# Routing rows to experts: a table of slots filled by scatter, or node numbers found by a product and rows gathered

## The chip, the cores and the metric

One core of a Trainium2 chip runs the whole kernel. A core has five engines that work side by side and wait for each other through semaphores: TensorE (PE, matrix products), VectorE (DVE), ScalarE (ACT), GpSimd (POOL) and SyncE (SP), which here issues transfers. Working memory is SBUF, 128 partitions wide; products land in PSUM (`ps`); large arrays lie in HBM. The metric is the time of one execution on the device in microseconds (us). TensorE's clock has two levels, 1.2 and 2.4 GHz; the profile shows what was granted as 0.50 and 1.00.

## The reference, cut to what matters

A graph network over 6250 nodes, a first mixture of experts, an attention layer and a second mixture of experts are computed one after the other. The change is in the last, which gives each node to one of 8 experts with room for C = 977 nodes:

```python
logits = x @ gate_w + gate_b
probs = softmax(logits); idx = argmax(probs); prb = probs[idx]
one_hot = one_hot(idx, E)
pos = (cumsum(one_hot, axis=0) * one_hot).sum(-1) - 1      # place of the node in its expert
kept = pos < C
buf = zeros((E, C, D)).at[idx, where(kept, pos, C)].set(x, mode='drop')
hmid = relu(einsum('ecd,edf->ecf', buf, w1) + b1)           # D = 256, 1024 hidden
ybuf = einsum('ecf,efd->ecd', hmid, w2) + b2
y = nan_to_num(ybuf[idx, min(pos, C - 1)] * (prb * kept))
out = x_before_norm + y                                     # x above is the layer norm of it
```

## The kernel before, in words

Rows of 256 values stand 128 to a tile, node n in partition n mod 128 of tile n div 128: 49 tiles, the last with 106 nodes. Each stage of the kernel is a block in which every engine has its own list of instructions in written order; a barrier of all engines ends it. There is no scheduler: the order in the code is the order on the engine.

*Attention* (`attend`) runs over the 49 tiles. GpSimd gathers two sets of rows for each tile, VectorE adds the result into `m.x`, TensorE and ScalarE make the gate's logits, and SP stores the finished rows to `out`, four tiles at a time (L2267), and waits for these stores at the end of the stage.

*Slots* (`assign_slots`). VectorE takes the largest logit of each node, a one-hot of the expert, and by two products and a running sum over tiles the place in the expert (L2459). The place gives `to`, the row of the slot table in which the node belongs; a node beyond the capacity gets a row number out of bounds. Nearly all steps wait for the one before them. `m.extra` holds four numbers for each node: gate weight, scale and shift of the layer norm, node number.

*Dispatch* (`dispatch`). VectorE and ScalarE copy each tile of `m.x` and its four numbers into a ring of 14 rows of 260 values; GpSimd scatters each to the table `slots` in HBM (L2520). SP loads the first expert's weights meanwhile. The table was filled with zeros at the start of the kernel (L252, L254), so that unused slots hold nothing.

*Experts* (`expert_slots`). One expert after the other, each as two halves of four tiles of 128 slots (the second half begins a little early, so that 977 slots make eight whole tiles; the repeated slots are written only once). SP loads the rows of an expert from `slots` (L2595), ScalarE rescales them (L2669), TensorE turns them (L2615), and the products run in three f32 parts of a high and a low half: up to 1024 hidden values in eight blocks, and down again, four blocks behind. ScalarE takes each block with bias and Relu (L2699) and rounds it (L2704); VectorE makes the low part (L2791). After a half, VectorE adds the bias (L2752), GpSimd multiplies by the gate's weight (L2835) and clears the buffer of the result (L2840), VectorE removes what isn't finite (L2760 to L2780), and GpSimd adds the old row (L2849) and scatters the row to `out` (L2852). This work on one half lies beside the products of the next. The buffers of rows are three experts deep (`ROW_BUFFERS`), and lie in the memory of `m.x`.

The functions that the diff touches, with the profile's line numbers:

## Time and profile before

| what | us |
|---|---|
| runs shown, median (lowest to highest) | 2762.51 (2762.14 to 2766.76) |
| the profiled execution, its own time | 2763.72 |
| its span, first to last instruction | 2762.0 |
| PE, DVE, ACT, POOL busy in the span | 2306.8, 1567.8, 1046.1, 1435.4 |
| slot stage, from the profile's order of time | 2266.6 to 2286.07 |
| dispatch stage | 2286.07 to 2356.93 |
| expert stage up to its first product | 2356.93 to 2368.84 |
| first to last product of the experts | 2368.84 to 2738.48 |

The busy times are sums over the whole kernel; the stages differ, and each has to be read by itself. Slice by slice the page shows it (a digit is a tenth, 40 slices of 69 us each; the dispatch stage lies in the slices 34 and 35 from the left):

```profile
PE   6726999999976999999799997699967440799996
DVE  7797999999882111111111145455577872477776
ACT  6144555555530001011000002445547541566663
POOL 0066777777605767767376660000051746266666
```

### The profile page before, as it was taken

How to read it: one execution, taken by the hardware profiler on the slowest of the kernel's cores; microseconds unless marked ns; L12 is line 12 of the kernel's file. 1: busy time of each engine (PE TensorE's matmuls, PEld its weight loads, DVE VectorE, ACT ScalarE, POOL GpSimd, SP SyncE). 2: the span in 40 equal slices, each digit the busy share in tenths (PEclk: the TensorE clock that was granted, in tenths of full speed). 3: DMA queues.
4: the chain of work that ended last, by engine and by line, in shares of the span. 5: the costliest groups of instructions: out<-in, count | busy, mean ns of one | idle time of the engine just before them, and what ended most of it. 6: DMA issues, size and time to landing. Idle time of an engine off the chain costs nothing. (4 is left out here: it accounts for less than half of the span.)

```text
span 2762.0 us, 41892 instructions
## 1 busy us (share of the span) xinstructions
PE 2306.8 (84%) x14224; PEld 1641.1 (59%) x14224; DVE 1567.8 (57%) x2963; ACT 1046.1 (38%) x2502; POOL 1435.4 (52%) x1573
## 2 busy tenths in 40 slices
PE   6726999999976999999799997699967440799996
PEld 5714666666753555555445442699954440699996
DVE  7797999999882111111111145455577872477776
ACT  6144555555530001011000002445547541566663
POOL 0066777777605767767376660000051746266666
PEclk9998999999997999999899998899989555899998
DMA  7046888898736666666498960100003321231310
GB/s 237 12 154 244 303 292 315 308 314 296 260 110 228 214 206 202 207 197 195 145 303 294 298 216 9 39 0 0 0 26 87 107 75 55 80 111 55 97 34 3
DMA packets 241309, 436.87 MB, mean 158 GB/s; under 512 B 40982, under 2 KB 202024, under 8 KB 235895
## 3 DMA queue, kind: packets, MB, share of 16 engines
q1 hardware_dynamic: 179448, 241.32, 26.9%
q0 software_dynamic: 54688, 128.21, 14.6%
q10 hardware_dynamic: 7008, 65.21, 6.2%
q8 instruction: 95, 1.56, 0.2%
q14 instruction: 70, 0.57, 0.1%
HBM read 330.07 MB, written 116.37 MB: 162 GB/s over the span
## 5 line engine op out<-in xcount | busy, mean ns | idle before, releaser
L861 POOL DMA_INDIRECT e_row_ring<-table,row_source x620 | 592.6, 956 | 268.4 <-issue 226.1
L1416 POOL DMA_INDIRECT e_row_ring<-table,row_source x360 | 344.3, 957 | 230.9 <-issue 191.1
L965 PE MATMUL ps<-e_counts,x 128*128 128x512 f16 (+1 forms) x1372 | 400.5, 374 | 12.0 <-DMA e_counts<-counts 11.5
L1538 PE MATMUL ps<-e_counts,x 128*128 128x512 f16 (+1 forms) x1568 | 390.8, 374 | 18.6 <-DMA e_counts<-counts 16.8
L805 ACT CAST e_staging<-ps 128x392 f16<-128x392 f32 x640 | 307.8, 487 | 248.4 <-PE ps L956 224.5
L899 DVE TENSOR_TENSOR e_hot_hi<-digits,ps 128x1568 f16<-128x1568 f16 x160 | 284.6, 1779 | 0.0
L956 PEld LDWEIGHTS ps<-e_hot_hi,e_hot_lo 128*128 128x128 f16 x1280 | 178.8, 146 | 139.2 <-ACT e_staging L805 26.0
L965 PE MATMUL ps<-e_counts,agg 128*128 128x512 f16 x980 | 236.1, 382 | 15.3 <-DMA e_counts<-counts 15.3
L956 PE MATMUL ps<-e_hot_hi,e_hot_lo 128*128 128x196 f16 x1280 | 218.5, 257 | 21.3 <-DVE e_hot_hi L899 15.4
L1538 PEld LDWEIGHTS ps<-e_counts,x 128*128 128x128 f16 x1568 | 152.9, 98 | 134.3 <-DMA e_counts<-counts 17.2
L896 DVE TENSOR_TENSOR e_hot_lo<-digits,ps 128x1024 f16<-128x1024 f16 x160 | 194.6, 1216 | 51.8 <-PE ps L956 50.6
L1000 PE MATMUL ps<-e_row_ring,e_row_hot 128*128 128x256 f16 (+1 forms) x1240 | 210.2, 262 | 8.2 <-DMA e_row_ring<-table,row_source 8.2
L886 DVE TENSOR_TENSOR e_row_hot<-row_place,ps 128x1280 f16<-128x1280 f16 x62 | 91.7, 1482 | 211.7 <-PE ps L1000 211.5
L2080 POOL TENSOR_TENSOR x<-x,beta 128x256 f32 (+1 forms) x49 | 41.9, 894 | 314.1 <-POOLq L75 314.1
L1448 DVE TENSOR_TENSOR e_row_hot<-row_place,ps 128x1280 f16<-128x1280 f16 x36 | 53.4, 1487 | 266.5 <-PE ps L1566 256.6
L1000 PEld LDWEIGHTS ps<-e_row_ring,e_row_hot 128*128 128x128 f16 x1240 | 119.5, 99 | 77.7 <-DMA e_row_ring<-table,row_source 10.3
L1878 PE MATMUL ps<-exp_w_hi,exp_hid_lo 128*128 128x256 f32 x512 | 143.3, 280 | 0.0
L965 PEld LDWEIGHTS ps<-e_counts,x 128*128 128x128 f16 x1372 | 130.1, 98 | 22.0 <-DMA e_counts<-counts 11.9
L1878 PE MATMUL ps<-exp_w_hi,exp_hid_hi 128*128 128x256 f32 x512 | 142.7, 279 | 0.0
L1878 PE MATMUL ps<-exp_w_lo,exp_hid_hi 128*128 128x256 f32 x512 | 142.6, 278 | 0.0
L965 PEld LDWEIGHTS ps<-e_counts,agg 128*128 128x128 f16 x980 | 88.7, 98 | 89.5 <-DMA e_counts<-counts 16.4
L1566 PE MATMUL ps<-e_row_ring,e_row_hot 128*128 128x256 f16 x720 | 137.4, 273 | 1.0 <-DMA e_row_ring<-table,row_source 1.0
(426 smaller groups left out, 5045.7 us busy)
## 6 DMA issues: line engine op xcount, KB each, us to landing
e_counts<-counts SPq DMA_DIRECT2D x161, 896.0 KB
counts<-e_staging ACTq DMA_DIRECT2D x40, 1568.0 KB
exp_w<-in_ffn_w SPq DMA_DIRECT2D x16, 1024.0 KB
e_row_ring<-table,row_source POOLq DMA_INDIRECT x980
table<-x SPq DMA_DIRECT2D x98, 128.0 KB, 1.9
e_counts<-counts SPq DMA_DIRECT2D x14, 672.0 KB
x<-slots SPq DMA_DIRECT2D x64, 130.0 KB, 5.1
heads_table<-proj_out SPq DMA_DIRECT2D x49, 130.0 KB, 2.6
```

Source lines behind the costliest of these rows:

```text
L805: nc.scalar.copy(staging[:, t % STAGING, :, at * cell:(at + 1) * cell] .rearrange("p h (g d) -> p h g d", g=2), pair_ps(n).rearrange("p (g ...
L861: nc.gpsimd.indirect_dma_start(out=row_ring[:, x % (row_groups * G), :], out_offset=None, in_=table[:, :], in_offset=bass.IndirectOffsetOn ...
L886: nc.vector.tensor_tensor(row_hot[:, n % 2, :, :], m.row_place[:, listed(n // 2), first:first + half_tile].unsqueeze(2) .to_broadcast([P, ...
L896: nc.vector.tensor_tensor(hot_lo[:, i % HOT_SETS, :, :], m.digits[:, 0, at].unsqueeze(1).to_broadcast([P, P, HOT_SET]), scale_ps(P).unsque ...
L899: nc.vector.tensor_tensor(hot_hi[:, i % HOT_SETS, :, :], m.digits[:, 1, at].unsqueeze(2).to_broadcast([P, HOT_SET, W]), scale_ps(W).unsque ...
L956: mm = nc.tensor.matmul(pair_ps(n)[:, side * W:(side + 1) * W], hot_lo[:, i % HOT_SETS, :, j], hot_hi[:, i % HOT_SETS, j, :], start=True, ...
L965: mm = nc.tensor.matmul(block_ps(b, k), own[:, h, half_of(k, half)], ring[:, n % S, 0:tiles_of(b), h % L, :], start=(h == 0 and half == 0) ...
L1000: mm = nc.tensor.matmul(row_ps(i), row_hot[:, x // half_tile % 2, c % half_tile, :], row_ring[:, x % (row_groups * G), half * width:(half ...
L1416: nc.gpsimd.indirect_dma_start(out=row_ring[:, x % (row_groups * G), :], out_offset=None, in_=table[:, :], in_offset=bass.IndirectOffsetOn ...
L1538: mm = nc.tensor.matmul(block_ps(b, k), m.h[:, h, half_of(k, half)], ring[:, n % S, 0:tiles_of(b), h % L, :], start=(h == 0 and half == 0) ...
L1566: mm = nc.tensor.matmul(row_ps(), row_hot[:, x // half_tile % 2, c % half_tile, :], row_ring[:, x % (row_groups * G), half * D:(half + 1) ...
L1878: last = nc.tensor.matmul(out, left[i], right[j], start=start and n == 0, stop=stop and n == 2, skip_group_check=True)
```

## The change

Nothing is sent to a slot table any more; the map from node to slot is turned round. A slot number is split into a tile of slots (64 of them, eight for each expert) and a partition in it (`at`). For each of the 49 tiles of nodes, ScalarE makes a one-hot of `at` over 128 columns, as Relu(1 - (i - at)^2), the squares tile by tile, the Relu for seven tiles at once; VectorE makes a one-hot of the slot tile over 64, times the four numbers of the node (256 columns); TensorE adds up the 49 products of the two in one bank of PSUM. What comes out is, for each slot, the four numbers of its node, zero where there is none. Two lists follow from the node number: `home`, where results go, and `fetch`, which row to gather; a slot without a node has a `home` out of bounds and fetches row 6271, the table's last. The rows come from `rows_table`, a second copy of what the attention stage stores, since `out` is written by the experts. GpSimd gathers them, two experts ahead. The scaling by the gate's weight moves from GpSimd to ScalarE. The zeroing of the table, the dispatch stage and its ring fall away; the first expert's weights load in the slot stage.

```diff
@@ attend, SyncE @@
+                sp.dma_start(rows_table[t * P:(t + 4) * P, :].rearrange("(t p) d -> p t d", p=P), m.x[:, t:t + 4, :])\
+                    .then_inc(rows_stored, 16)
...
-            sp.wait_ge(rows_stored, 16 * (m.full_tiles // 4 + 1))
...
+            sp.dma_start(rows_table[m.full_tiles * P:m.tiles * P, :], m.x[:, m.full_tiles, :]).then_inc(rows_stored, 16)
+            sp.wait_ge(rows_stored, 32 * (m.full_tiles // 4 + 1))
@@ assign_slots, ScalarE @@
+            act.wait_ge(at_masked, 1)
+            for g in range(T // G):
+                for t in range(g * G, (g + 1) * G):
+                    nc.scalar.activation(hot_at[:, t, :], m.iota[:], ACT.Square, bias=minus_at[:, t:t + 1])\
+                        .then_inc(squared, 1)
+                act.wait_ge(squared, (g + 1) * G)
+                nc.scalar.activation(hot_at[:, g * G:(g + 1) * G, :], hot_at[:, g * G:(g + 1) * G, :], ACT.Relu,
+                                     bias=m.ones[:, 0:1], scale=-1.0).then_inc(hot_at_made, 1)
@@ assign_slots, TensorE @@
+            for t in range(T):
+                if t % G == 0:
+                    pe.wait_ge(hot_at_made, t // G + 1)
+                pe.wait_ge(hot_tile_made, t + 1)
+                last = nc.tensor.matmul(slot_ps(), hot_at[:, t, :], hot_tile[:, t, :, :].rearrange("p s w -> p (s w)"),
+                                        start=(t == 0), stop=(t == T - 1), skip_group_check=True)
+            last.then_inc(inverted, 1)
@@ assign_slots, VectorE @@
+            link(nc.vector.tensor_scalar(second[:], place[:], float(fresh[TE // 2]), None, ALU.is_ge))
+            link(nc.vector.scalar_tensor_tensor(within[:], second[:], -float(middle), place[:], ALU.mult, ALU.add))
...
+            nc.vector.scalar_tensor_tensor(minus_at[:], at[:], -1.0, kept_f[:], ALU.mult, ALU.add).then_inc(at_ready, 1)
+            link(nc.vector.tensor_scalar(code[:], code[:], -float(TE), float(E * TE), ALU.mult, ALU.add))
+            link(nc.vector.tensor_tensor(tile[:], tile[:], code[:], ALU.add))
+            for t in range(T):
+                nc.vector.scalar_tensor_tensor(hot_tile[:, t, :, :], tile_id[:].unsqueeze(2).to_broadcast([P, E * TE, EXTRA]),
+                                               tile[:, t:t + 1],
+                                               m.extra[:, t, :].unsqueeze(1).to_broadcast([P, E * TE, EXTRA]),
+                                               ALU.is_equal, ALU.mult).then_inc(hot_tile_made, 1)
+
+            dve.wait_ge(inverted, 1)
+            nc.vector.tensor_copy(m.slot_extra[:].rearrange("p s w -> p (s w)"), slot_ps())
+            link(nc.vector.tensor_scalar(slot_f[:], slot_ps().rearrange("p (s w) -> p s w", w=EXTRA)[:, :, 3],
+                                         float(NO_NODE), None, ALU.add))
+            nc.vector.tensor_copy(m.home[:], slot_f[:])
+            nc.vector.tensor_scalar(m.fetch[:], slot_f[:], float(T * P - 1), None, ALU.min)
@@ dispatch @@
-def dispatch(nc, m, a, slots):
@@ expert_slots, SyncE @@
-                for i in range(TE):
-                    if e >= ROW_BUFFERS:
-                        sp.wait_ge(home_added, (e - ROW_BUFFERS) * TE + i + 1)
-                    sp.dma_start(rows[:, e % ROW_BUFFERS, i, :], slots[e * C + starts[i]:e * C + starts[i] + P, :])\
-                        .then_inc(rows_landed[e % ROW_BUFFERS][i], 16)
@@ expert_slots, ScalarE @@
+            def scale(k, i):
+                n = k * T + i
+                act.wait_ge(biased, n + 1)
+                nc.scalar.activation(y[:, i, :], y[:, i, :], ACT.Identity, scale=m.slot_extra[:, n, 0:1]).then_inc(scaled, 1)
...
+                        if (h or not first) and f < T:
+                            scale(e * 2 + h - 1, f)
@@ expert_slots, GpSimd @@
+            def fetch(e, i):
...
+                if e >= ROW_BUFFERS:
+                    pool.wait_ge(home_added, (e - ROW_BUFFERS) * TE + i + 1)
+                    nc.gpsimd.nop(nofuse=True)
+                nc.gpsimd.indirect_dma_start(
+                    out=rows[:, b, i, :], out_offset=None, in_=rows_table[:, :],
+                    in_offset=bass.IndirectOffsetOnAxis(ap=m.fetch[:, e * TE + i:e * TE + i + 1], axis=0))\
+                    .then_inc(rows_landed[b][i], 16)
...
+            for e in range(ROW_BUFFERS - 1):
+                for i in range(TE):
+                    fetch(e, i)
             for e in range(E):
-                find_home(e)
                 for h in range(2):
-                    scale(e, h)
+                    clear(e, h)
+                    if e + ROW_BUFFERS - 1 < E:
+                        for i in range(h * T, (h + 1) * T):
+                            fetch(e + ROW_BUFFERS - 1, i)
                     send_home(e, h)
```

How this stands on the engines. GpSimd before, from the dispatch stage (`slots` is the table, `exp_y` the expert's result, `exp_res` the row to send):

```order
189 L2520 DMA slots<-disp_ring,to 7816x260 x49
190 L72 UNCONDITIONAL_BRANCH
191 L74 ISA
192 L2820 UNCONDITIONAL_BRANCH
193 L2857 MEMSET exp_skipped 128x8
194 L2861 AFFINE_SELECT exp_skipped<-exp_skipped 128x1 x2
195 L2827 TENSOR_TENSOR exp_home_f<-x,exp_skipped 128x8
196 L2829 CAST exp_home<-exp_home_f 128x8
197 L2835 TENSOR_SCALAR exp_y<-exp_y,x 128x256
198 L2840 MEMSET exp_res 128x256
```

GpSimd after, from the last instruction of the slot stage to the first addition of the expert stage:

```order
186 L2417 AFFINE_SELECT slot_minus_at<-slot_minus_at 128x1
187 L72 UNCONDITIONAL_BRANCH
188 L74 ISA
189 L2828 UNCONDITIONAL_BRANCH
190 L2835 DMA x<-rows_table,fetch 128x256 x16
191 L2846 MEMSET exp_res 128x256 x4
192 L2835 DMA x<-rows_table,fetch 128x256 x4
193 L2854 TENSOR_TENSOR exp_res<-exp_res,x 128x256
194 L2857 DMA out<-exp_res,home 6250x256
```

The 49 scatters are gone, and sixteen gathers stand ahead of everything in the expert stage; the scaling is gone from this engine, and four gathers stand between the clearing and the sending of each half.

ScalarE before, from the slot stage through dispatch:

```order
887 L2406 ACT_TABLE_LOAD
888 L2406 ACTIVATE slot_low<-slot_low 128x392
889 L72 UNCONDITIONAL_BRANCH
890 L2506 UNCONDITIONAL_BRANCH
891 L2511 COPY disp_ring<-extra 128x4 x49
892 L72 UNCONDITIONAL_BRANCH
893 L2662 UNCONDITIONAL_BRANCH
894 L2669 ACTIVATE x<-x 128x256 x2
```

ScalarE after, the same place (the pair of squares and Relu stands seven times):

```order
887 L2424 ACT_TABLE_LOAD
888 L2424 ACTIVATE slot_low<-slot_low 128x392
889 L2428 ACTIVATE slot_hot_at<-iota,slot_minus_at 128x128 x7
890 L2431 ACTIVATE slot_hot_at<-slot_hot_at,ones 128x896
891 L2428 ACTIVATE slot_hot_at<-iota,slot_minus_at 128x128 x7
892 L2431 ACTIVATE slot_hot_at<-slot_hot_at,ones 128x896
893 L2428 ACTIVATE slot_hot_at<-iota,slot_minus_at 128x128 x7
894 L2431 ACTIVATE slot_hot_at<-slot_hot_at,ones 128x896
```

The 49 short copies of dispatch have given way to 49 squares and seven Relus, with no table load among them, and they stand inside the slot stage, ahead of its barrier.

ScalarE after, further on, where the second half of the first expert begins (`exp_hid` is a hidden block):

```order
943 L2703 ACTIVATE exp_hid<-ps,exp_b 128x512
944 L2708 CAST exp_hid_hi<-exp_hid 128x512
945 L2668 ACTIVATE x<-x,slot_extra 128x256
946 L2703 ACTIVATE exp_hid<-ps,exp_b 128x466
947 L2708 CAST exp_hid_hi<-exp_hid 128x466
948 L2674 ACTIVATE exp_y<-exp_y,slot_extra 128x256
949 L2678 CAST exp_cols_hi<-ps 128x2x128
950 L2703 ACTIVATE exp_hid<-ps,exp_b 128x466
951 L2708 CAST exp_hid_hi<-exp_hid 128x466
```

The scaling of `exp_y` now stands between the rounding of a hidden block and the next work of this engine, where before the rounding of the turned columns followed at once.

## Rows read from the trace of the kernel before

**Rows 1.** Table of stages: us, each engine's busy time (instructions), clock, DMA share, GB/s.

```profile
2286.07:2356.93 70.86, 0.00 (x0) 0.00 (x0) 13.48 (x49) 8.20 (x49) 48.45 (x49) 0.50 0.17 54
...
2368.84:2738.48 369.64, 366.29 (x2416) 335.96 (x2416) 269.81 (x575) 230.23 (x398) 227.00 (x254) 0.99 0.20 65
```

**Rows 2.** Order of time, GpSimd: start us, us, what; last scatter, first instruction of the expert stage.

```profile
2349.42 0.98 POOL L2520 DMA_INDIRECT slots<-disp_ring,to  x1 [0.30 <-issue]
2356.94 0.10 POOL L2857 MEMSET exp_skipped<- 128x8 f32 x1 [6.54 <-POOLq L75]
```

**Rows 3.** Order of time, VectorE, slot stage.

```profile
2283.72 0.19 DVE L2459 TENSOR_SCALAR slot_place<-slot_place 128x49 f32<-128x49 f32 x1
...
2284.64 0.21 DVE L2464 TENSOR_TENSOR slot_to<-slot_first,slot_place 128x49 f32<-128x49 f32 x1
```

**Rows 4.** Order of time, VectorE, attention stage: one tile.

```profile
2226.57 0.48 DVE L2343 SCALAR_TENSOR_TENSOR x<-att_head_sum,att_inv,x 128x256 f32 x1
2226.97 0.16 DVE L2314 TENSOR_TENSOR att_flat<-att_left,att_rows 128x4 f32<-128x4 f32 x1
...
2228.91 0.48 DVE L2343 SCALAR_TENSOR_TENSOR x<-att_head_sum,att_inv,x 128x256 f32 x1
```

**Rows 5.** Order of time, ScalarE: bias of 256, copy of 256, cast of 1024.

```profile
2259.46 0.51 ACT L2246 ACTIVATE att_off_mean<-x,att_minus_mean 128x256 f32<-128x256 f32 x1 [0.21 <-DVE att_minus_mean L2356]
2259.87 0.35 ACT L2253 COPY att_cols<-ps 128x256 f32<-128x256 f32 x1
...
2366.38 1.05 ACT L2682 CAST exp_w_hi<-exp_w 128x1024 fp32r<-128x1024 f32 x1
```

**Rows 6.** Order of time, TensorE, projection: records at the low and the high clock.

```profile
2053.41 1.97 PE L2190 MATMUL ps<-proj_w,proj_cols 128*128 128x264 f32 x4
...
2119.23 2.84 PE L2190 MATMUL ps<-proj_w,proj_cols 128*128 128x264 f32 x12
```

**Rows 7.** Table of stages, other stretches: attention, before and after the clock rises.

```profile
2200.00:2262.00 62.00, 34.36 (x157) 32.20 (x157) 54.67 (x222) 33.93 (x158) 40.39 (x42) 0.50 0.33 98
2366.00:2373.00 7.00, 4.32 (x11) 3.32 (x11) 5.22 (x6) 5.27 (x7) 0.00 (x0) 0.51 0.30 97
2373.00:2380.00 7.00, 7.00 (x38) 5.93 (x37) 2.77 (x4) 6.73 (x13) 0.00 (x0) 1.00 1.00 327
```

**Rows 8.** Order of time, VectorE, attention: the wait behind a store.

```profile
2149.04 0.16 DVE L2314 TENSOR_TENSOR att_flat<-att_left,att_rows 128x4 f32<-128x4 f32 x1 [1.55 <-DMA att_left<-left_table,att_src_col]
```

**Rows 9.** Groups of instructions, attention stage: xcount, busy us, mean ns, idle before, releasers.

```profile
L2303 POOL DMA_INDIRECT att_left<-left_table,att_src_col x49 | 46.3, 945 | 14.9 <-issue 14.6 <-ACT att_dst_col L2233 0.3
```

**Rows 10.** One tile's instructions, attention rows: landing after the issue.

```profile
DMA to landing us min/median/max: 2.8/2.9/3.4
```

**Rows 11.** Order of time, ScalarE and TensorE, start of the expert stage.

```profile
2364.79 0.60 ACT L2669 ACTIVATE x<-x 128x256 f32<-128x256 f32 x1
...
2368.84 0.77 PE L1878 MATMUL ps<-exp_cols_hi,exp_w_lo 128*128 128x512 f32 x1 [2.68 <-DVE exp_w_lo L2737]
```

**Rows 12.** Groups of instructions, expert stage, GpSimd.

```profile
L2835 POOL TENSOR_SCALAR exp_y<-exp_y,x 128x256 f32<-128x256 f32 x64 | 80.9, 1263 | 45.4 <-DVE exp_y L2752 45.4
L2852 POOL DMA_INDIRECT out<-exp_res,exp_home x64 | 74.8, 1169 | 51.1 <-POOL exp_res L2849 47.9 <-DVE exp_res L2780 2.4 <-DMA out<-exp_res,exp_home 0.8
```

**Rows 13.** Order of time, VectorE: last low part of a half, bias after it.

```profile
2480.64 0.68 DVE L2791 TENSOR_TENSOR exp_hid_lo<-exp_hid,exp_hid_hi 128x512 fp32r<-128x512 f32 x1
...
2485.91 1.42 DVE L2752 TENSOR_TENSOR exp_y<-ps,exp_b 128x256 f32<-128x256 f32 x4 [3.63 <-PE ps L1878]
```

**Rows 14.** Who waited for whom, expert stage: us, times, longest.

```profile
PE ps L2615 <- DVE exp_cols_lo L2731: 3.3, 7, 0.5
```

**Rows 15.** Order of time, GpSimd: the slowest scaling.

```profile
2513.57 2.98 POOL L2835 TENSOR_SCALAR exp_y<-exp_y,x 128x256 f32<-128x256 f32 x1
```

**Rows 16.** Order of time, VectorE and GpSimd, last half.

```profile
2741.77 0.52 DVE L2780 COPY_PREDICATED exp_res<-exp_good,exp_clamp 128x256 f32<-128x256 int32 x1
...
2743.98 0.72 POOL L2849 TENSOR_TENSOR exp_res<-exp_res,x 128x256 f32<-128x256 f32 x1
```

177 lines of the change are left out of this document (66 added, 111 removed).

## The prediction

> **What bounds the kernel now.** I read the table of stages first, then the order of time of each engine around the changed stages, then who waited for whom in the expert stage. The profiled execution took 2763.72 us, its span is 2762.0, so 1.7 us lie outside; the median of the runs shown is 2762.5, 1.2 below the profiled one. A difference found in the span is taken over to the median.
>
> The whole dispatch stage stands on the path: for 70.86 us, from 2286.07 to 2356.93, TensorE does nothing and GpSimd is busy 48.45 us [rows 1]. It issues 49 scatters, the last at 2349.42, and the expert stage's first instruction is at 2356.94 [rows 2]; the rest is the last landing and the barrier. Nothing lies beside it that the end needs. The expert stage is another thing: in 369.64 us TensorE is busy 366.29 at granted clock 0.99 (2.4 GHz) [rows 1], so there only what TensorE waits for counts.
>
> **The slot stage, which gets longer.** Up to the running count nothing of weight moves: one more copy of 64 elements stands before the one-hots, some 0.1 us; the copy of the node numbers goes into a wait for TensorE. From the place (2283.72, now 2283.8) the old chain needs 0.92 us for the four steps to 2284.64, 0.23 each [rows 3]. The new one has the test for kept (0.2), then ten steps, of which one isn't waited for: 2.3 us. So the negated position starts at 2286.35, and with its own 0.2 and GpSimd's mask ScalarE starts at about 2286.9.
>
> ScalarE: an ACTIVATE of 256 with a bias lasts 0.51 and the next starts 0.41 later, 0.10 of it overlapping; a COPY of 256 lasts 0.35; a CAST of 1024 lasts 1.05 [rows 5]. That is (1.05 - 0.35) / 768 = 0.9 ns an element and 0.16 for the bias. A square of 128 then lasts 0.51 - 128 x 0.9 ns = 0.40, a step of 0.30; the Relu over 896 lasts 0.35 + 640 x 0.9 ns + 0.16 = 1.08, a step of 0.98, with 0.06 to wait for the last square. A group of seven: 2.1 + 0.06 + 0.98 = 3.14; seven groups 22.0, end at 2308.9, first group ready at 2290.05.
>
> VectorE: the fused operation of 256 elements steps 0.40 (2226.57 to 2226.97) [rows 4], so 49 x 0.40 = 19.6, from 2286.95 to 2306.6. It is ahead of ScalarE and hides.
>
> TensorE: 49 products of f32, 128 x 256, each as two records. At the low clock a record of 264 columns steps (1.97 - 0.65) / 3 = 0.44, at the high one (2.84 - 0.39) / 11 = 0.223 [rows 6] (0.65 and 0.39 are one record's length). For 256 columns and two records: 0.86 low, 0.43 high. The engine comes cold: its granted clock is 0.50 (1.2 GHz) over 62 us in which it is busy for 34.36; in the expert stage, fed without gaps from 2368.84, it has 0.51 up to 2373 and 1.00 from then on [rows 7]. Here too it is fed without a gap: seven cold products last 6.0 us, a group comes every 3.14. I let the clock rise as long after the first product as in rows 7, 4.1 us, at 2294.1: 4.7 products are done, 2.3 follow in 1.0, and the other 42 need 42 x 0.435 = 18.3. End at 2313.4, with the last record 2313.8. Four short VectorE operations (0.9) and the barrier (0.7, as between the two stages of before): the expert stage starts at 2315.4 instead of 2356.93. **Minus 41.5.**
>
> **The attention stage, which stores its rows twice.** SP issues 13 more stores. Behind one store of 512 KB VectorE waited 1.55 us for a gather [rows 8]; it then catches up, since a tile takes it 2.34 us (2226.57 to 2228.91) [rows 4] and GpSimd needs 2 x 1.24 = 2.48, (46.3 + 14.6) / 49 being the step of a gather [rows 9]. The last store but one falls some 8 us before the stage's end, so part of a second such wait remains, and the last stores are awaited at the end, beside the row statistics that close the stage. Bounds: 0 (all caught up) and +4 (two stores late and the awaited landing). I take **+1.0**, near the one wait seen less what is caught up.
>
> **The start of the expert stage.** Before, the eighth tile's rescaling starts at 2364.79, that is 7.86 after the start, and the first product at 2368.84, 4.05 later [rows 11]. Now the eight gathers stand on GpSimd: a gather steps 1.24 [rows 9] and lands 2.9 after its issue [rows 10]. Eighth: 0.3 + 7 x 1.25 + 2.9 = 11.95. **Plus 4.1.** Weights don't count here, since their load starts 19 us earlier than before in the queue of SP. Behind the sixteen first gathers nothing on GpSimd is due for 40 us.
>
> **The expert stage.** GpSimd loses 64 scalings of 1.26 us [rows 12], ScalarE gains 64 like the rescaling of 0.60 [rows 11], a step of 0.50 with the overlap of rows 5. I cost this at nothing; the cover is this. In a first half four scalings push ScalarE back by 4 x 0.5 = 2.0. The last low part of the hidden rows is made by VectorE at 2480.64, ends at 2481.3, and the bias waits for the last product until 2485.91 [rows 13]; the twelve products of 256 columns that need the low part take 1.3 us at 2.4 GHz, so they start at about 2484.4, 3.1 later. 2.0 fits into 3.1 with 1.1 left. In a second half VectorE is behind ScalarE at its first tile, and there TensorE already waits 3.3 us in all [rows 14]; relief from GpSimd could give that back, the push could double it. Bounds -3.5 and +8, I take **0**. SP loses 64 loads; its weight loads are no later for it. The 48 further gathers are two experts ahead of use.
>
> GpSimd's own account: 227.0 busy in eight experts [rows 1] is 28.4 each; less 8 x 1.26 = 10.1, plus 8 x 0.8 between addition and scatter (51.1 / 64 now) [rows 12] and some 2.4 for the buffers just sent makes 27. With 8 gathers of 1.24 to 1.5 (a scatter here averages 1.17 beside VectorE [rows 12], and 0.3 go between two) it is 37 to 39 of the 46.2 that an expert has.
>
> **The end.** The first tile's result was ready at 2741.77 + 0.52 = 2742.3, but GpSimd, still scaling, took it at 2743.98 [rows 16]; from there it runs back to back to the end. ScalarE scales instead, and not later than VectorE asks. **Minus 1.7.**
>
> **Zeroing the slot table.** Three stores (7816 rows of 1040 bytes, 8.1 MB) leave the kernel's first stage. What ends that stage is the count of edges on TensorE and VectorE, and it needs none of them. 0; bounds -1 and 0.
>
> **Sum:** -41.5 + 1.0 + 4.1 + 0 - 1.7 + 0 = -38.1. Span 2723.9, and 2762.5 - 38.1 = **2724.4** for the median.
>
> **Rivals.** *The clock stays low in the inversion.* For: rows 7, 0.50 over 62 us at more than half busy. Against: there every other microsecond is a gap, here none. Then 49 x 0.87 = 42.6 from 2290.05 on, end 2332.7, 18.9 later: 2743. *The cover of the expert stage is thinner than I read.* If the 1.1 left is eaten because VectorE's clamps stay long, with gathers where scalings were, and 1 us an expert is lost: 8 x 1.0, 2732. For: only one microsecond is left. Against: VectorE gets rid of a neighbour. *GpSimd becomes the pace of the expert stage: slower than before.* A scaling on GpSimd averages 1.26 us [rows 12] and took up to 2.98 beside VectorE [rows 15]. If a gather's issue lasts as long as that, it steps 3.3; GpSimd's 27 + 8 x 3.3 = 53.4 exceeds 46.2 by 7.2, in the six experts that fetch 43 us: 2767. It decides above (46.2 - 27) / 8 = 2.4 a gather, and eats the whole gain at 3.2. Against: 64 scatters beside the same VectorE work average 1.17 [rows 12]. Unfilled slots all read one row of the table, which the trace of before can't price; that would show as the same thing, a late landing.
>
> SBUF — State Buffer (the Trainium skill, "SBUF: two separate sides" and the section on bandwidth pools) speaks against this change: a GpSimd-issued DMA beside a VectorE copy can't write its descriptors, some 0.62 us becoming 3.1. The scatters of rows 12 don't show that. By the page's figure, an estimate, a gather would be 3.4 and the kernel at about 2772.
>
> **How the numbers follow.** Forecast 0.68, its own range 2717 to 2731 (attention -1 to +3, experts -3.5 to +3, the rest by a microsecond or two). Low clock 0.12. Thin cover 0.14. GpSimd as pace 0.05; nothing gained for another reason 0.01. The range 2716 to 2743 leaves out the last two, half of the low clock and a little below. 0.2% (5.5 us) is what a measurement of this kernel can tell from no change: faster 0.94, same 0.01, slower 0.05.
>
> **What would show it.** The expert stage starts near 2316; 49 products with ScalarE's Relu as what ends their waits, granted clock 1.00 after some 4 us; eighth gather landed 12 us into the stage; the stretch from first product to last 369 to 370 us; a gather's issue near 1.0 to 1.2; first addition of the last four within 0.3 of its result. Wrong it is if TensorE stays at 0.50 there, if the stretch of products is over 373, or if the attention stage ends after 2270.

## The result, and the profile after

The changed kernel takes **2730.03 us** (median of 4 runs, 2727.15 to 2731.19), the kernel before 2763.16 beside it (2762.14 to 2766.76). The ratio is 0.9876, with a 95% interval of 0.9864 to 0.9889: 33 us gained, where 38 were predicted. The profiled execution took 2731.19 with a span of 2729.5.

The account is made by stretches between marks that both traces have: the first gathered sum of the attention stage, the first instruction of the row statistics behind its last tile, the first instruction of the slot stage on VectorE, the first instruction of the expert stage on GpSimd, its first product, its last product, and the end.

| stretch | before | after | change | predicted |
|---|---|---|---|---|
| start to first gathered sum (no part of the change but the zeroing) | 2132.94 | 2134.20 | +1.26 | 0 |
| attention, to its row statistics | 126.45 | 127.87 | +1.42 | +1.0 |
| statistics to slot stage | 7.29 | 7.29 | 0 | 0 |
| slot stage (and dispatch) to the expert stage | 90.26 | 49.67 | -40.59 | -41.5 |
| expert stage to its first product | 11.90 | 19.43 | +7.53 | +4.1 |
| first product to last | 369.36 | 369.54 | +0.18 | 0 |
| last product to the end | 23.80 | 21.50 | -2.30 | -1.7 |
| sum | 2762.0 | 2729.5 | -32.5 | -38.1 |

The new slot stage, in order of time on ScalarE and TensorE (start us, us, instruction, then the idle time before it and who ended it):

```profile
2289.89 2.15 ACT L2428 ACTIVATE slot_hot_at<-iota,slot_minus_at 128x128 f32<-128x128 f32 x7 [15.13 <-POOL slot_minus_at L2417]
2292.07 1.04 ACT L2431 ACTIVATE slot_hot_at<-slot_hot_at,ones 128x896 f32<-128x896 f32 x1
2293.02 2.14 ACT L2428 ACTIVATE slot_hot_at<-iota,slot_minus_at 128x128 f32<-128x128 f32 x7
...
2293.17 23.59 PE L2444 MATMUL ps<-slot_hot_tile,slot_hot_at 128*128 128x256 f32 x98 [13.66 <-ACT slot_hot_at L2431]
```

A group of seven steps 3.13 us (2289.89 to 2293.02), as worked out, and the 98 records end 23.6 us after the first. The clock did what [rows 7] did, as the table of stages shows (us, then busy time by engine, granted clock, DMA share, GB/s):

```profile
2293.17:2295.00 1.83, 1.83 (x4) 1.51 (x5) 1.83 (x5) 1.83 (x7) 0.00 (x0) 0.50 0.00 0
2295.00:2297.20 2.20, 2.20 (x7) 1.71 (x6) 2.20 (x7) 2.17 (x6) 0.00 (x0) 0.50 0.01 4
2297.20:2299.50 2.30, 2.30 (x11) 2.00 (x10) 2.30 (x7) 2.27 (x6) 0.00 (x0) 0.91 0.00 0
2299.50:2316.80 17.30, 17.26 (x80) 14.85 (x79) 9.84 (x25) 12.21 (x32) 0.00 (x0) 1.00 0.00 1
...
2338.46:2708.00 369.54, 366.86 (x2415) 336.42 (x2416) 275.43 (x575) 250.75 (x458) 201.99 (x232) 1.00 0.27 65
```

The last row is the expert stage from first to last product. TensorE is busy 366.86, as in [rows 1]; ScalarE has 20.5 us more and GpSimd 25.0 less, and the stretch did not move. The step that came out differently is the start of that stage, here VectorE, GpSimd, ScalarE and TensorE, with only the first, second and eighth fetch and use left in:

```profile
2317.50 0.19 DVE L2521 TENSOR_SCALAR fetch<-slot_slot_f 128x64 int32<-128x64 f32 x1
2319.03 0.96 POOL L2835 DMA_INDIRECT x<-rows_table,fetch  x1 [29.18 <-POOLq L75]
2320.30 0.95 POOL L2835 DMA_INDIRECT x<-rows_table,fetch  x1 [0.30 <-issue]
...
2322.88 0.60 ACT L2668 ACTIVATE x<-x,slot_extra 128x256 f32<-128x256 f32 x1 [11.04 <-DMA x<-rows_table,fetch]
...
2324.37 0.60 ACT L2668 ACTIVATE x<-x,slot_extra 128x256 f32<-128x256 f32 x1 [0.89 <-DMA x<-rows_table,fetch]
...
2327.80 0.95 POOL L2835 DMA_INDIRECT x<-rows_table,fetch  x1 [0.30 <-issue]
...
2334.43 0.60 ACT L2668 ACTIVATE x<-x,slot_extra 128x256 f32<-128x256 f32 x1 [0.56 <-DMA x<-rows_table,fetch]
...
2338.46 0.77 PE L1870 MATMUL ps<-exp_cols_hi,exp_w_lo 128*128 128x512 f32 x1 [2.68 <-DVE exp_w_lo L2745]
```

GpSimd issues every 1.25 us, as predicted. But ScalarE, which takes each tile the moment it has landed, steps (2334.43 - 2322.88) / 7 = 1.65. The first tile is used 3.85 after its issue, the eighth 6.6. Each tile falls another 0.4 us behind, so this is a rate of transfer and not a constant. From the last tile to the first product it is 4.03, as in [rows 11]. The question for the experiments is what makes 128 rows of 1 KB take 1.65 us, and the smaller question is how much of the rest is only wander.

### The profile page after: what moved, and what is told of

Read it like the earlier page. It is cut to its first block and busy times, and to the rows that moved or that the text cites. A ratio compares the mean times of both kernels' runs of the same rounds, so it can differ in the third digit from the quotient of the medians.

```text
span 2729.5 us, 41933 instructions
## 1 busy us (share of the span) xinstructions
PE 2331.9 (85%) x14322; PEld 1662.0 (61%) x14322; DVE 1580.3 (58%) x2975; ACT 1081.5 (40%) x2573; POOL 1371.4 (50%) x1506
## 5 line engine op out<-in xcount | busy, mean ns | idle before, releaser
L948 PE MATMUL ps<-e_hot_hi,e_hot_lo 128*128 128x196 f16 x1280 | 218.6, 257 | 20.5 <-DVE e_hot_hi L891 14.5
L957 PEld LDWEIGHTS ps<-e_counts,x 128*128 128x128 f16 x1372 | 129.9, 98 | 21.5 <-DMA e_counts<-counts 11.6
```

The source lines that it names most:

```text
L948: mm = nc.tensor.matmul(pair_ps(n)[:, side * W:(side + 1) * W], hot_lo[:, i % HOT_SETS, :, j], hot_hi[:, i % HOT_SETS, j, :], start=True, ...
L957: mm = nc.tensor.matmul(block_ps(b, k), own[:, h, half_of(k, half)], ring[:, n % S, 0:tiles_of(b), h % L, :], start=(h == 0 and half == 0) ...
```

## The experiments

Changes are against the changed kernel unless told otherwise. Where only one execution was timed, its trace is read by its stretches and not by its total.

**Wander of the untouched stages.** The changed kernel again.

> The changed kernel a second time, for its stages. In its first profile the attention stage began 1.26 us later than in the kernel before (first gathered sum 2134.20 against 2132.94), in stages that the change does not touch, and grew by 1.4 itself. Theory (stages that are not touched wander by a microsecond or two from one execution to the next): the start of the attention stage is somewhere from 2130 to 2137, and from there on the distances repeat within 0.5: last statistics of a row 127.6 later, slot stage to first fetch 49.7, first fetch to first product 19.4. Rival (removing the zeroing of the slot table moved the stages behind it): the start lies again 1.0 to 1.5 above the kernel before.

Measured: 2731.32 us (2724.06 to 2732.3), ratio 0.9871, interval 0.9852 to 0.989. The first gathered sum is at 2134.87. The stretches are 127.76, 49.66, 19.38, 369.69 and 21.45: all within 0.15 of the first profile. Two profiles are few, though: over the kernels further down, where the code of a stretch is the same, attention with two stores takes 127.56 to 128.78, the slot stage 49.08 to 50.50 and the products 369.18 to 370.05. Over this and the following kernels, whose stages ahead of attention are the same instructions, the first gathered sum lies anywhere from 2129.97 to 2136.67; the kernel before has 2132.94 in its one profile. The start is therefore wander of several microseconds and the +1.26 says nothing of the change; the stretches behind it repeat within 0.9 to 1.4, and a smaller difference in one profile is not evidence by itself. The slot stage spreads with TensorE's clock: from the first product of the inversion it stands at 0.50 for 4.43 us in the first two profiles and for 3.15 to 6.14 over ten. The rival, a fixed cost of 1 to 1.5, falls.

**Rows in order.**

```diff
-            nc.vector.tensor_scalar(m.fetch[:], slot_f[:], float(T * P - 1), None, ALU.min)
+            nc.vector.tensor_copy(m.fetch[:], near[:])      # near: rows 0..4095, twice
```

> The fetch takes rows 0 to 4095 in order, twice over, instead of the rows of the slots; no two partitions of a tile read the same row, and the unfilled slots no longer read row 6271 together. The result is therefore that of other rows. Theory A (the transfer itself is slow: a gather of 128 rows of 1 KB occupies the DMA engines for 1.65 us, whatever the rows): tiles of the first expert still follow each other by 1.6 to 1.7 us, first fetch to first product 19.0 to 19.6. Theory B (many slots read one row at once): the spacing falls to the issue's 1.25, first product 3 us earlier, 16 to 16.5. Theory C (rows out of order cost page openings in the memory): as B.

Measured: first fetch to first product **15.42** instead of 19.43. The tiles on ScalarE:

```profile
2319.18 0.60 ACT L2670 ACTIVATE x<-x,slot_extra 128x256 f32<-128x256 f32 x1 [9.69 <-DMA x<-rows_table,fetch]
2320.48 0.60 ACT L2670 ACTIVATE x<-x,slot_extra 128x256 f32<-128x256 f32 x1 [0.71 <-DMA x<-rows_table,fetch]
...
2327.87 0.60 ACT L2670 ACTIVATE x<-x,slot_extra 128x256 f32<-128x256 f32 x1 [0.30 <-DMA x<-rows_table,fetch]
```

They step 1.24, the pace of the issue, and the first is there 2.7 after its issue (2316.47). A gather of that size does not by itself take 1.65; theory A falls. What the other rows have that these haven't is open between B and C. Here the engine's share of DMA is 0.37 where it was 0.79 (rows shown with the next run).

**Half the bytes.**

```diff
-                    out=rows[:, b, i, :], out_offset=None, in_=rows_table[:, :],
+                    out=rows[:, b, i, 0:D // 2], out_offset=None, in_=rows_table.rearrange("n (h d) -> (n h) d", h=2),
```

> Each fetch takes 128 rows of 512 bytes instead of 1024 (the table seen as rows half as long, so the numbers of other rows; the upper half of each tile keeps what it had). Theory A1 (a fetch is limited by its bytes, 80 GB/s): spacing is then the issue's 1.25 and the eighth tile is there 2.9 to 3.5 after its issue, so first fetch to first product is 16 to 16.5. Theory A2 (it is limited by the count of rows, 128 whatever their size): spacing stays at 1.65, first product 19.4.

Measured: spacing 1.66, first product after 19.17. Halving the bytes makes no difference that can be seen. Three tables of stages, of the changed kernel, of the rows in order and of this one, each over its fetches:

```profile
2321.00:2334.00 13.00, 4.46 (x14) 2.02 (x14) 2.22 (x6) 5.75 (x13) 9.70 (x11) 0.52 0.79 83
```

```profile
2318.00:2327.00 9.00, 4.13 (x12) 1.74 (x12) 2.13 (x5) 5.18 (x12) 6.87 (x8) 0.54 0.37 107
```

```profile
2320.00:2333.00 13.00, 4.46 (x14) 2.03 (x14) 2.22 (x6) 5.75 (x13) 9.88 (x11) 0.52 0.78 49
```

The last two figures of each are the DMA engines' busy share and GB/s. With the slots' own numbers the engines are busy 0.79 of the time for 83 GB/s, and 0.78 for 49 with half the bytes; with rows in order 0.37 for 107. What keeps the engines busy depends on which rows are read, and 128 rows of 512 bytes cost what 128 of 1024 do. That the latter is so was theory A2's reading, but A2 in its own words ("128 rows whatever they are") had fallen with the run before.

**Rows at random, and rows eight apart.** Two kernels that keep neighbours apart; in the first hardly a row is read twice in a tile, in the second none:

```diff
-            nc.vector.tensor_scalar(m.fetch[:], slot_f[:], float(T * P - 1), None, ALU.min)
+            nc.vector.tensor_copy(m.fetch[:], m.src[:, 0:E * TE])     # the first
+            nc.vector.tensor_copy(m.fetch[:], near[:])                # the second: row 8 p + 512 i + e
```

> The fetch takes the source numbers of the edges as rows: 128 different rows in no order, scattered over the whole table, hardly any twice, none for an unfilled slot; the result is that of other rows. With rows in order the tiles followed each other by 1.24 us and the first product came 15.4 after the first fetch, with the slots' own rows 1.65 and 19.4. Theory R (what counts is that neighbouring rows lie together): spacing 1.6 or more, first product at 19 to 20. Theory H (it was the one row shared by unfilled slots, or the even step of some eight rows between neighbours): spacing 1.25, 15.4 to 16.5.

> The fetch takes every eighth row, 8 KB from one partition to the next, which is about the mean step of an expert's own rows; no row twice in a tile. Theory R (rows that don't lie together are slow, whatever the step): spacing 1.6 or more, first product 19 to 20 after the first fetch. Theory S (an even step is a case of its own): far above 1.65, or at 1.25. Theory H (the row shared by unfilled slots): 1.25 and 15.4.

Measured: at random, spacing 1.26 and 15.53 to the first product; eight apart, 1.26 and 15.89. Both keep the pace of rows in order and reach the first product within 0.5 of it, so theories R and S fall. What is left is H, the row that unfilled slots share. It was easy to overlook how much that is. I had thought of it as the tail of each expert; but the reference's routing of these inputs gives the eight experts 0, 5750, 353, 7, 6, 1, 0 and 133 of the 6250 nodes. The first expert, the one whose fetches stand in the open, is empty: every one of its 1024 places reads row 6271.

Two things more say that it is the sharing and not that one row or table. The fetches of the run with half the bytes share another piece of the table (half of row 3135), and those of the next run share row 6271 of another table: their tiles follow by 1.66 and 1.65. And in the changed kernel itself the second expert's places are all filled; its seventh fetch, issued while the first expert's tiles were still coming late, landed 2.7 after its issue:

```profile
DMA to landing us min/median/max: 2.7/2.7/2.7
```

**One store.**

```diff
-                sp.dma_start(rows_table[t * P:(t + 4) * P, :] ..., m.x[:, t:t + 4, :]).then_inc(rows_stored, 16)
-        expert_slots(nc, m, a, rows_table, out)
+        expert_slots(nc, m, a, <heads_table seen as rows of 256>, out)
```

> The second store of the attention stage is left out, and the expert stage fetches from the table of projected rows instead, so its rows are others. Theory (the doubled stores delay VectorE's gathers): the stretch from the first gathered sum to the last row statistics is again that of the kernel before, 126.2 instead of 127.6, and the whole kernel is 1 to 1.5 us faster than the changed one. Rival (it is no more than wander): the stretch stays at 127.6.

Measured: the attention stretch is 126.39, against 126.45 before and 127.56 to 128.78 in the eleven profiles with two stores: the doubled stores cost 1.1 to 2.4, 1.6 in the mean, and leaving them out gives all of it back. The totals (2726.66 median, 2725.62 to 2731.91, beside 2731.32 of the changed kernel, 2724.06 to 2732.3) overlap and do not tell 1.4 us; its own start wandered to 2136.65. The verdict rests on the stretch.

**Scaling back on GpSimd.**

```diff
-                        if (h or not first) and f < T:
-                            scale(e * 2 + h - 1, f)
+                    pool.wait_ge(biased, n + 1)       # in clear(), ahead of each memset
+                    nc.gpsimd.tensor_scalar(y[:, i, :], y[:, i, :], m.slot_extra[:, n, 0:1], None, ALU.mult)
```

> One part of the change undone: the scaling of the results goes back from ScalarE to GpSimd, ahead of each clearing. Theory (ScalarE hid it, and only the end gained): the stretch from the first product to the last stays at 369.5, the part behind the last product grows by 1.5 to 2.3 us, to 23 to 23.7; the fetches stand between, 8 x 1.3 an expert, so GpSimd comes to 37 + 10 of 46 us and the stretch of products may grow by some us: with it the kernel is 2 to 5 us slower than the changed one. Rival (the scaling costs on ScalarE what it gives at the end): no difference within 1 us.

Measured: 2737.43 us (2735.09 to 2740.95), 6 more than the changed kernel; ratio 0.9909, interval 0.9891 to 0.9927. The end behind the last product is 23.65 instead of 21.5, +2.15. The stretch of products is 371.94, +2.4, and GpSimd is busy 269 us in it instead of 202; TensorE's wait for VectorE's low parts is 5.0 instead of 2.7. About 0.4 of the 2.4 is TensorE's clock, which is low for 4.3 us from the first product instead of 3.5. That it is GpSimd's lateness which VectorE hands on fits, but is argued only. In this kernel's last half GpSimd scales and clears four times before the first addition:

```profile
2716.42 1.07 POOL L2840 TENSOR_SCALAR exp_y<-exp_y,slot_extra 128x256 f32<-128x256 f32 x1
2717.44 0.30 POOL L2845 MEMSET exp_res<- 128x256 f32 x1
2717.72 0.72 POOL L2853 TENSOR_TENSOR exp_res<-exp_res,x 128x256 f32<-128x256 f32 x1
```

while in the changed kernel it is idle and takes the result as soon as VectorE has it:

```profile
2708.20 0.31 POOL L2846 MEMSET exp_res<- 128x256 f32 x1 [0.40 <-DMA out<-exp_res,home]
2711.73 0.82 POOL L2854 TENSOR_TENSOR exp_res<-exp_res,x 128x256 f32<-128x256 f32 x1 [3.22 <-DVE exp_res L2788]
```

From the last product to this addition it is 5.8 us before and 3.7 after [rows 16]. Moving the scaling was therefore not neutral in the loop: together with the fetches GpSimd can't carry it for nothing. The remaining 1.5 of the 6 lies in stages that this edit leaves alone (attention 128.78, 0.4 above any other profile, and slot stage 50.43, within the spread above); in the slot stage the clock is low for 6.1 us instead of 4.4, which is about 0.8.

**Scaling twice.**

```diff
                             scale(e * 2 + h - 1, f)
+                            nc.scalar.activation(spare[:], <slot_extra flat>, ACT.Identity, scale=m.slot_extra[:, 0, 0:1])
```

> ScalarE does a second ACTIVATE of 128 x 256 beside each of the 60 scalings in the loop, into a buffer that nobody reads. It tells how thin the cover is. Prediction's reading (1.1 us left in each first half after four scalings of 0.5): a further 2.0 exceeds it by 0.9, so 7 to 8 first halves give 6 to 7 us, the stretch of products 376. Rival (the cover is larger than I read, since TensorE's queue ahead of the low part is longer): the stretch stays within 1 us of 369.5. Rival (there is none left): 4 x 0.5 x 15 halves = 30 us more.

Measured: 373.84 from the first product to the last, +4.3 (one execution). That is between "within 1 us" and the 6 to 7 of my reading, and far from 30, so the scaling that the change put on ScalarE is hidden and a second one isn't, or not wholly. Who TensorE waited for in the changed kernel, and in this one:

```profile
PE ps L2613 <- DVE exp_cols_lo L2739: 2.7, 10, 0.3
```

```profile
PE ps L2614 <- DVE exp_cols_lo L2741: 4.3, 14, 0.4
```

Of the 4.3 this is 1.6. Another 1.3 is not the scaling at all: from its first product TensorE stands at 0.50 for 6.1 us here and for 3.5 in the changed kernel (its row 2342.00 to 2344.50 has 1.00):

```profile
2340.00:2342.50 2.50, 2.50 (x7) 1.96 (x6) 0.69 (x1) 1.75 (x4) 1.93 (x2) 0.50 1.03 376
2342.50:2345.00 2.50, 2.50 (x12) 2.01 (x11) 0.69 (x1) 2.44 (x6) 0.95 (x1) 0.99 1.04 362
```

The last 1.4 is spread within busy stretches that the records don't resolve. With the clock taken off, the second operation costs 3.0, or 0.4 in each first half where 0.9 was expected: the cover is thin, and some 0.5 us more per first half than I gave it.

**Weights first.**

```diff
+            round_w1(0, first=True)
+            round_w2(0, first=True)
             for i in range(TE):
                 norm_rows(0, i)
 ...
-            round_w1(0, first=True)
-            round_w2(0, first=True)
```

(and VectorE's splits likewise).

> In the first expert ScalarE rounds and VectorE splits the weights ahead of the tiles and not behind them; they are in place long before, and both engines wait 4 us for the first fetch. Then nothing stands between the last tile's low part and the first product: first fetch to first product 17.4 instead of 19.4, if the fetches are as before. But the split of the weights lets SP load the next expert's, 2 MB, at about 6 us into the stage instead of 20, beside the fetches. Theory (the DMA engines are the limit of the fetches, 0.75 to 0.96 busy): the fetches slow down, spacing over 2.0, first product at 20 or later. Rival (fetches and loads add up, as in 2342 to 2348, where 350 to 389 GB/s moved): 17.4.

Measured: 21.56 to the first product, 2.1 worse instead of 2.0 better. The order of time shows the collision: SP's load of the next expert's weights is at 2321.84, freed by the early split, and the tiles then come 2.27 apart.

```profile
2321.80 1.97 POOL L2835 DMA_INDIRECT x<-rows_table,fetch  x1 [0.30 <-issue]
2321.84 0.38 SPq L2527 DMA_DIRECT2D exp_w<-in_ffn_w  x1
...
2325.61 0.60 ACT L2668 ACTIVATE x<-x,slot_extra 128x256 f32<-128x256 f32 x1 [2.44 <-DMA x<-rows_table,fetch]
...
2329.21 0.60 ACT L2668 ACTIVATE x<-x,slot_extra 128x256 f32<-128x256 f32 x1 [2.74 <-DMA x<-rows_table,fetch]
```

The rival, that loads and fetches add up, falls for fetches that are awaited one by one. The next version holds the load until the second expert's rows have landed.

**A warm inversion.**

```diff
+            pe.wait_ge(at_ready, 1)
+            for t in range(4):
+                nc.tensor.matmul(m.ps[:, 3, 0:2 * P], m.ones[:], flat(one_hot[:])[:, 0:2 * P], start=True, stop=True, ...)
             for t in range(T):
```

> Four products of 128 x 256 whose result nobody reads stand ahead of the inversion, from the moment the places are known, so TensorE is busy 3.5 us earlier. Theory (the clock rises 4.1 us after the engine is fed without gaps): at the first product of the inversion it has 0.6 left at the low clock; the inversion from its first to its last product is 21.5 to 22 instead of 23.6, unless ScalarE's groups (7 x 3.12, last one ready 18.7 after the first) are the bound; so 1.5 to 1.9 us faster. Rival (the groups bound it already): no change.

Measured: the 98 records take 22.00 instead of 23.59, and slot stage to first fetch is 48.03 instead of 49.67, so 1.6 us in its place. Over the ten profiles without the unread products these are 22.95 to 24.48 and 49.08 to 50.50, so it gains 1.0 to 2.5:

```profile
2290.00 3.78 PE L2442 MATMUL ps<-slot_one_hot,ones 128*128 128x256 f32 x8 [10.01 <-DVE slot_minus_at L2510]
2293.65 22.00 PE L2447 MATMUL ps<-slot_hot_tile,slot_hot_at 128*128 128x256 f32 x98
```

In the totals (2729.7, 2726.01 to 2731.31) that is inside the wander. It prices the low clock in the inversion, which still lasts 0.5 us of it here, at 1.6 of the 23.6; the rest is 49 products of f32 at full speed and ScalarE's groups.

**The parts together.** Weights first with the next load held back; the first half starts when four tiles are there, the other four are turned between its products; unread products ahead of the inversion and ahead of the first half.

```diff
+                if e == 1:
+                    for i in range(TE):
+                        sp.wait_ge(rows_landed[1][i], 16)
-                pe.wait_ge(cols_split, (e + 1) * TE)
+                    pe.wait_ge(cols_split, T if first and h == 0 else (e + 1) * TE)
+                        if h == 0 and first and f < T:
+                            turn(0, T + f, first=True)
+            keep_warm(11)          # and two after each of the first three turns
```

> A version that should beat both kernels: the first expert's weights are rounded and split ahead of its rows, while the next expert's are not loaded before its rows have landed; its first half starts when four tiles are there, and the other four are turned between its products; products that nobody reads keep TensorE busy ahead of the inversion and ahead of the first half. Theory (the start waits for the eighth fetch, and for the weights behind it): first product 10.2 to 11 us after the first fetch instead of 19.4, inversion 1.6 shorter as in the run with it alone, first half at the high clock from its start, 2.0 less, four turns of 0.35 inside the stretch of products: 11 to 12 us less than the changed kernel, about 2718.5. Rival (the first half then waits inside, for tiles 5 to 8 or for the second expert's rows, landed 1.65 apart up to 48 us into the stage): the stretch of products grows from 369.6 by what the start gains, and the kernel stays within 3 us of 2730.

Measured: **2721.45 us** (2721.29 to 2724.97), ratio to the kernel before 0.9842, interval 0.9825 to 0.9858: about 9 less than the changed kernel. First fetch to first product is 11.25 (8.2 less), the inversion stage 48.03 (1.6 less), and the stretch of products 370.16, which keeps what the start gained; the rival falls. Short of the 11 to 12: the start came at the top of its expected range, and the stretch grew by 0.6. In the changed kernel the first eight steps from product to product take 3.54, here 2.19 with one turn among them, so the high clock gives about 1.4 to 1.7 and not 2.0; the rest of the stretch is 2.0 longer, with the turns and TensorE's waits for their rows in it, where 1.4 was expected. TensorE's first half:

```profile
2329.58 0.60 ACT L2683 ACTIVATE x<-x,slot_extra 128x256 f32<-128x256 f32 x1 [0.72 <-DMA x<-rows_table,fetch]
...
2331.59 0.50 PE L1870 MATMUL ps<-exp_cols_hi,exp_w_lo 128*128 128x512 f32 x1 [0.93 <-DVE exp_cols_lo L2763]
2331.93 0.40 PE L1870 MATMUL ps<-exp_cols_lo,exp_w_hi 128*128 128x512 f32 x1
2332.17 0.39 PE L1870 MATMUL ps<-exp_cols_hi,exp_w_hi 128*128 128x512 f32 x1
```

The fourth tile is what it waits for, and from the second on a product of 512 steps 0.24, not 0.43.

**Unfilled slots read nothing.** On top of that version:

```diff
-                    out=rows[:, b, i, :], out_offset=None, in_=rows_table[:, :],
-                    in_offset=bass.IndirectOffsetOnAxis(ap=m.fetch[:, e * TE + i:e * TE + i + 1], axis=0))
+                    out=rows[:, b, i, :], out_offset=None, in_=out[:, :],
+                    in_offset=bass.IndirectOffsetOnAxis(ap=m.home[:, e * TE + i:e * TE + i + 1], axis=0),
+                    bounds_check=m.nodes - 1, oob_is_err=False)
-                sp.dma_start(rows_table[...], m.x[:, t:t + 4, :]).then_inc(rows_stored, 16)
+    cuts = [0] + list(range(3, T, G)) + [T]      # groups of 3, 7, ..., 7, 4
```

Each node is in one slot only, so its row in the output is still the attention stage's when it is fetched. An unfilled place keeps an old row, is multiplied by its scale of 0, and its result goes nowhere.

> The combined version with the fetches changed: they take the rows from the output itself (so the attention stage stores once, as before), and numbers above the last node are not fetched at all, so that unfilled slots read nothing; the first group of the inversion is three tiles instead of seven and the last four, and the unread products start 2.4 us earlier. By the reference's own routing the first expert gets none of the 6,250 nodes, the second 5,750, the third 353: all 1,024 places of the first expert's eight tiles read row 6271. Theory H (128 reads of one row are what took 1.65 us a tile; 128 different rows took 1.25, bound by the issue): tiles follow by 1.25 to 1.3, the first is there 2.7 or less after its issue, first product 8 to 9 us after the first fetch instead of 11.25. Attention 126.4 as with one store, inversion stage 47 or less (48.0 in the version before it). Together 4 to 5.5 us less than the 2721.5 of the combined version, about 2717. Rival (skipping does not spare the time, because the description of each place is written and walked through all the same): spacing stays at 1.6.

Measured: **2718.05 us** (2716.85 to 2719.36, 5 runs), ratio 0.9823, interval 0.981 to 0.9837: 48 less than the kernel before (2766.24 beside it), 12 less than the changed kernel. ScalarE:

```profile
2320.12 1.16 ACT L2681 ACTIVATE x<-x,slot_extra 128x256 f32<-128x256 f32 x2
2321.59 0.37 ACT L2691 CAST exp_cols_hi<-ps 128x256 fp32r<-128x256 f32 x1 [0.32 <-PE ps L2617]
2322.93 0.60 ACT L2681 ACTIVATE x<-x,slot_extra 128x256 f32<-128x256 f32 x1 [0.96 <-DMA x<-out,home]
2323.43 0.35 ACT L2691 CAST exp_cols_hi<-ps 128x256 fp32r<-128x256 f32 x1
2324.20 0.60 ACT L2681 ACTIVATE x<-x,slot_extra 128x256 f32<-128x256 f32 x1 [0.41 <-DMA x<-out,home]
```

The third and fourth tile are now 1.27 apart, and the wait of 0.96 for the third comes from its issue, which took 1.97 beside VectorE's split of the weights. The one fetch of the first expert whose landing the trace shows landed 2.2 after its issue. First fetch to first product is 9.16. So H holds from both sides: other rows for all places, and no rows for the empty ones, both bring the pace back to that of the issue. The attention stretch is 126.72, 0.8 to 2.1 below those with two stores. Only the regrouping gave nothing: the slot stage stays at 48.01 where 47 or less was expected, since TensorE runs through the three early tiles and then waits 1.56 for the second group, with 46 of the 49 products still ahead.

```profile
2291.29 1.56 PE L2447 MATMUL ps<-slot_hot_tile,slot_hot_at 128*128 128x256 f32 x6 [0.63 <-ACT slot_hot_at L2430]
2294.41 20.61 PE L2447 MATMUL ps<-slot_hot_tile,slot_hot_at 128*128 128x256 f32 x92 [1.56 <-ACT slot_hot_at L2430]
```

## Why the prediction was right, and by what it missed

2724.4 was predicted with 2716 to 2743, and 2730.0 was measured. Faster was right, and so was the mechanism of the large term. The steps:

- **Slot stage instead of dispatch, -41.5:** -40.6. Groups of 3.13, the inversion's length (23.6) and the clock's rise some 4.4 us after the first product (0.91 as the mean from 2297.2 to 2299.5, 1.00 from there on) all came nearly as worked out. For the last there is luck in it: the 4.1 was taken from one row, and over ten profiles the rise comes 3.15 to 6.14 after the first product. The 0.9 missing is the barrier and what stands around it (1.35 from the last VectorE operation's end to the first fetch, where I put 0.7 from another stage's barrier), and 0.3 in the chain ahead of ScalarE's first square.
- **Attention, +1.0:** +1.42 in the first pair of profiles and 1.6 in the mean over all of them, shown by the run with one store (126.39). The bound held; I took a little too much off for what VectorE catches up.
- **Start of the expert stage, +4.1: the step that failed.** It was +7.53. The term that was mis-sized is the landing of the eighth fetch, 2.9 after its issue, which I took from the attention rows [rows 10]. It measured 6.6. Without the shared row the same term is right: 15.42 to 15.89 from fetch to first product in the three runs with other rows, where 15.7 had been worked out (11.95 + 4.05 = 16.0 counts from the stage's first instruction, 0.3 ahead of the first fetch; for the same reason this step missed by 3.7 rather than 3.4, and the slot stage by 0.6 rather than 0.9). The prediction had seen that unfilled slots all read one row, and left it aside as "a late landing" without a price; it also attached it to the rival about GpSimd's pace, where it did nothing. What was missing was the question how many slots are unfilled in the one expert whose fetches nothing covers. It is all of them.
- **Expert stage, 0:** +0.18. The cover holds once and not twice (+4.3 with a second operation, 3.0 without what the clock adds), and with the scaling's move undone the stretch grows by 2.4.
- **The end, -1.7:** -2.30. The first addition comes 2.05 earlier relative to the last product, not 1.7.
- **Zeroing, 0:** nothing can be seen beside a wander of 6.7 us in the start of the attention stage, and no run puts the zeroing back, so its price stays open.
- **Of the rivals,** the low clock did not stay (0.91 from 2297.2, 1.00 from 2299.5 on), the thin cover cost nothing here, GpSimd as pace neither: of the 64 fetches one issue takes 1.07 in the median and 1.73 at most, below the 2.4 from which it would decide, and the stretch of products stands at 369.5.

```profile
L2835 POOL DMA_INDIRECT x<-rows_table,fetch x64: 942/1070/1732, 2319.0 to 2627.6; - x64
```

The columns are the shortest, median and longest duration in ns and the first and last start. SBUF — State Buffer (the Trainium skill, the end of "A bandwidth-pool intuition that's wrong") has a transfer issued by GpSimd go from 0.62 to 3.1 us beside a VectorE copy; the prediction gave the time by that rule as about 2772. No issue of a fetch here took 3.1. The longest of all runs are 2.03 in the run with two scalings and 1.97 in several others, as the third fetch of the stage in the runs with weights first, all beside VectorE's subtractions over 1024 elements (of two operands, not a copy), where others take 0.95. The direction can be seen and the size can't.

Of the 5.6 us between forecast and span, 3.4 are the shared row, 1.3 the wander ahead of the attention stage, 0.9 the slot stage, 0.4 the stores, less 0.4 at the end and in the loop. The wander would have had to be in the range from the start; it was in no term.

## What to carry to other kernels

A gather's rate depends on its index values. Before pricing one by another's landing, ask which rows the indices name and how often, above all where padding is clamped to a single row, and let padding point beyond the bound so that nothing is read. What stands in the open at the start of a stage is worth more than what happens eight times under cover: starting with half the tiles, its weights ready and the next load held back, gave 8.2 us, more than any other part; taking the shared row away gave 4.0 by itself and 2.1 on top of that start. When work is moved earlier, look at which transfer its semaphore lets loose; here an earlier split of the weights cost 2 us until the next load was held back.

## What was not expected of the hardware

- 128 reads of one row of 1024 bytes in a gather take 1.65 us, in two tables, those of 512 bytes of one row 1.66, with the DMA engines 0.78 to 0.79 busy; 128 different rows, in order, eight apart or (but for a few that meet by chance) at random, come at the pace of the issue, 1.24 to 1.26, in order at a share of 0.37. Whether it is the memory or the path to it that serves them one after the other, no run here tells.
- Order among different rows made at most 0.5 us of difference, in one execution of each: 15.42, 15.53 and 15.89 us from first fetch to first product.
- A fetch whose places all lie beyond the bound is issued in 1.00 instead of 0.95 us and lands 2.2 after it, in the one case that the trace shows.
- The untouched stages ahead of attention, 2.1 ms of the kernel, ended 6.7 us apart in thirteen profiles of kernels that are the same up to there, while the stretches behind repeated within 0.9 to 1.4.
- TensorE, idle and then fed without a gap, kept its low clock (0.50) for 3.15 to 6.14 us from the first product of the inversion, over ten profiles of the same code; with it the inversion took 22.95 to 24.48 us.
